# Depthwise 7x7 and 13x13 convolutions by Toeplitz products: one half-block grid of operands in place of two aligned ones

## The edit

Both stages now keep one set of blocks displaced by half a block, `grid`. Partitions 0 to 63 and 64 to 127 of it are written one column of blocks apart, and in the 7x7 stage the quarters of 32 partitions are also written one row of blocks apart. A displaced block and its neighbours at the right, below, and below right hold all that a 7x7 kernel needs, so a channel takes four products (each of all 196 blocks); the 13x13 stage is displaced horizontally only and keeps six. Channels go in pairs: a copy moves both channels of a pair, a DMA loads the taps of both, a wait on the copies serves both. The 7x7 stage copies `grid` by four instructions of 32 partitions, the first on ACT and three on DVE; the 13x13 stage by two of 64 partitions, both on DVE. All taps are copied by DVE, in two instructions a pair. GpSimd only clears the tiles. The row of raw taps of a channel and a partition is 512 elements (552 before) for 7x7 and 640 (792 before) for 13x13, and one padded grid of taps a layer is prepared in place of two.

```diff
-GP = 40
-GROWS = 32
+GP = 32
+GROWS = 28
-RUN = [(rows - 1) * GP + 32 for rows in NROWS]
+NROWS = [16, 20]
+RUN = [rows * GP for rows in NROWS]
...
-    raw = s.sb("raw", [128, U, RUN[turn]])
-    mats = s.sb("mats", [128, R, 2, 24, 16])
-    xc = s.sb("xc", [128, R, IMG, BY, BX])
-    xs = s.sb("xs", [128, R, IMG * BY, BX])
+    CP = C // 2
+    tall = turn == 1
+    rows = 24 if tall else 16
+    held = slice(2, 2 + NROWS[turn]) if tall else slice(0, rows)
+    raw = s.sb("raw", [128, R, 2, RUN[turn]])
+    mats = s.sb("mats", [128, R, 2, 2, rows, 16])
+    grid = s.sb("grid", [128, R, 2, IMG, BY + 1 - turn, BX + 1])
...
+    def toeplitz(b, h):
+        return view(raw[:, b.buf(R), 0, 0:1], [[RUN[turn], 2], [GP, NROWS[turn]], [1, 16]], 16 * h)
+
+    def copies(t, b):
+        pair = bass.ds(t.n * 2, 2)
+        for h in range(2):
+            if tall:
+                at_ = slice(64 * h, 64 * h + 64)
+                yield (grid[at_, b.buf(R), :, :, :, h:h + BX].rearrange("p c i y x -> p c (i y) x"),
+                       X[at_, :, pair].rearrange("p (r x) c -> p c r x", x=BX))
+            else:
+                for v in range(2):
+                    at_ = slice(64 * h + 32 * v, 64 * h + 32 * v + 32)
+                    yield (grid[at_, b.buf(R), :, :, v:v + BY, h:h + BX],
+                           X[at_, :, pair].rearrange("p (i y x) c -> p c i y x", i=IMG, y=BY))
+
+    BY_ACT = 0 if tall else 1
...
         @block.gpsimd
         def _(pool):
-            nc.gpsimd.memset(mats[:, :, :, :, :], 0.0).then_inc(q["cleared"], 1)
-            nc.gpsimd.memset(xs[:, :, :, :], 0.0).then_inc(q["ready"], 1)
...
-                    last = nc.gpsimd.tensor_copy(dst[:, :, h:h + BX - 1], src[:, :, 1 - h:BX - h])
+            nc.gpsimd.memset(grid[:, :, :, :, :, :], 0.0).then_inc(q["cleared"], 1)
+            nc.gpsimd.memset(mats[:, :, :, :, :, :], 0.0).then_inc(q["cleared"], 1)
...
         @block.vector
-                nc.vector.tensor_copy(xc[:, b.buf(R)].rearrange("p i y x -> p (i y x)"), X[:, :, bass.ds(t.n, 1)].rearrange("p b o -> p (b o)"))\
-                    .then_inc(q["xc_ready"], 1)
-                dve.wait_ge(loaded[b.buf(U)], b.turn(U) * 16 + 16)
-                nc.vector.tensor_copy(mats[:, b.buf(R), 0, held, :], toeplitz(b, 0)).then_inc(q["mats_a"], 1)
+                for dst, src in list(copies(t, b))[BY_ACT:]:
+                    last = nc.vector.tensor_copy(dst, src)
+                last.then_inc(q["grid_dve"], 1)
+                dve.wait_ge(loaded[b.buf(R)], b.turn(R) * 16 + 16)
+                for h in range(2):
+                    last = nc.vector.tensor_copy(mats[:, b.buf(R), :, h, held, :], toeplitz(b, h))
+                last.then_inc(q["mats"], 1)
...
         @block.scalar
-                    nc.scalar.activation(mats[:, b.buf(R), 1, held, :], toeplitz(b, 1), ACT.Identity).then_inc(q["mats_b"], 1)
+                    for dst, src in list(copies(t, b))[:BY_ACT]:
+                        last = nc.scalar.activation(dst, src, ACT.Identity)
+                    last.then_inc(q["grid_act"], 1)
...
         @block.tensor
-                src = (xc[:, b.buf(R)], xs[:, b.buf(R)].rearrange("p (i y) x -> p i y x", i=IMG))
-                for i, (oy, sh) in enumerate(((0, 0), (0, 1), (-1, 0), (-1, 1), (1, 0), (1, 1))):
-                    ylo, yhi = max(0, -oy), BY - max(0, oy)
-                    m = mats[:, b.buf(R), sh, 8 * (1 - oy):8 * (1 - oy) + 8, :].rearrange("p r c -> p (r c)")
-                    last = nc.tensor.matmul(ps(b)[:, :, ylo:yhi, :], m, src[sh][:, :, ylo + oy:yhi + oy, :], start=(i == 0), stop=(i == 5))
-                last.then_inc(q["conv"], 1)
+                for c in range(2):
+                    if b.reached(4):
+                        pe.wait_ge(q["result"], b.n * 2 + c - 7)
+                    dst = ps(b, c).rearrange("p (i y x) -> p i y x", i=IMG, y=BY)
+                    if tall:
+                        steps = [(oy, h, 8 * (1 - oy), slice(max(0, -oy), BY - max(0, oy))) for oy in (0, -1, 1) for h in range(2)]
+                    else:
+                        steps = [(1 - v, h, 8 * v, slice(0, BY)) for v in range(2) for h in range(2)]
+                    for i, (oy, h, row, ys) in enumerate(steps):
+                        m = mats[:, b.buf(R), c, h, row:row + 8, :].rearrange("p r c -> p (r c)")
+                        src = grid[:, b.buf(R), c, :, ys.start + oy:ys.stop + oy, 1 - h:1 - h + BX]
+                        last = nc.tensor.matmul(dst[:, :, ys, :], m, src, start=(i == 0), stop=(i == len(steps) - 1))
+                    last.then_inc(q["conv"], 1)
```

More of the change, by code:

```diff
@@ L33, with first_row @@
 KW = 13
-GP = 40
-GROWS = 32
+GP = 32
+GROWS = 28
 GSZ = GROWS * GP
[L37 to L40, removed]
-RUN = [(rows - 1) * GP + 32 for rows in NROWS]
+GR, GC = 13, 23
+NROWS = [16, 20]
+RUN = [rows * GP for rows in NROWS]
+def first_row(i, line):
+    return GR - 6 - line if i else GR - line - (8 if line < 4 else 0)
 class Step:
@@ L158, in prepare @@
     zrow = s.sb("zrow", [CH, KC, HW])
-    padded = [[s.sb(f"pad{i}{h}", [CH, KC, GSZ]) for h in range(2)] for i in range(2)]
+    padded = [s.sb(f"pad{i}", [CH, KC, GSZ]) for i in range(2)]
     loaded, var_ok, inv_ok, zeroed, built, biased, stored, chain, cleared = (
@@ L179, in _ @@
             for i in range(2):
-                for h in range(2):
-                    sp.dma_start(d["taps"][i, h].rearrange("(k p) g -> p k g", k=KC), padded[i][h][:, :, :]).then_inc(stored, 16)
+                sp.dma_start(d["taps"][i].rearrange("(k p) g -> p k g", k=KC), padded[i][:, :, :]).then_inc(stored, 16)
             sp.wait_ge(biased, 1)
             sp.dma_start(d["bias"].rearrange("(k p) -> p k", k=KC), bias[:, :]).then_inc(stored, 16)
-            sp.wait_ge(stored, 16 * (4 * IMG + 4 + 1))
+            sp.wait_ge(stored, 16 * (4 * IMG + 2 + 1))
         @block.gpsimd
@@ L190, in _ @@
             for i in range(2):
-                for h in range(2):
-                    nc.gpsimd.memset(padded[i][h][:, :, :], 0.0).then_inc(cleared, 1)
+                nc.gpsimd.memset(padded[i][:, :, :], 0.0).then_inc(cleared, 1)
             pool.wait_ge(loaded, 16 * nload)
@@ L209, in _ @@
             dve.wait_ge(inv_ok, 1)
-            dve.wait_ge(cleared, 5)
+            dve.wait_ge(cleared, 3)
             then(nc.vector.tensor_tensor(inv[:, :, :], inv[:, :, :], bn[:, 0], ALU.mult))
@@ L221, in _ @@
             for i, (src, n_taps) in enumerate(((w7, 7), (merged, KW))):
[L222 to L233, removed]
+                lo = slice(GR - n_taps // 2, GR + n_taps // 2 + 1), slice(GC - n_taps // 2, GC + n_taps // 2 + 1)
+                for k in range(KC):
+                    grid = padded[i][:, k, :].rearrange("p (r g) -> p r g", g=GP)
+                    flipped = view(src[:, k, 0, 0:1], [[-n_taps, n_taps], [-1, n_taps]], n_taps * n_taps - 1)
+                    then(nc.vector.tensor_copy(grid[:, lo[0], lo[1]], flipped))
             nc.vector.nop().then_inc(built, 1)
@@ L254, in expand @@
     i, h = ih // 2, ih % 2
-    taps = d["taps"][i, h]
-    src = bass.AP(taps.tensor, taps.offset + (RLO[i] + 7 - r) * GP + 7 + group * XGROUP * GSZ, [[GSZ, XGROUP], [-1, 8], [1, RUN[i]]])
+    taps = d["taps"][i]
+    src = bass.AP(taps.tensor, taps.offset + first_row(i, r) * GP + GC - 16 + 8 * h + group * XGROUP * GSZ, [[GSZ, XGROUP], [-1, 8], [1, RUN[i]]])
     first = 64 * h + 8 * r
@@ L1121, in depthwise, with ps @@
     U, HEAD, R, G = 8, 8, 4, 4
-    raw = s.sb("raw", [128, U, RUN[turn]])
-    mats = s.sb("mats", [128, R, 2, 24, 16])
-    xc = s.sb("xc", [128, R, IMG, BY, BX])
-    xs = s.sb("xs", [128, R, IMG * BY, BX])
+    CP = C // 2
[5 more added lines that the diff above has]
+    grid = s.sb("grid", [128, R, 2, IMG, BY + 1 - turn, BX + 1])
     brow = s.sb("brow", [128, C])
     res = s.sb("res", [128, 2, G, NB]) if out is not None else None
-    first = turn * C
-    held = slice(RLO[turn], RLO[turn] + NROWS[turn])
+    first = turn * CP
     stored = s.sems("stored", 2) if out is not None else None
[L1132 to L1136, removed]
+    def ps(b, c):
+        return PS[:, 2 * b.buf(4) + c, 0:NB]
+    def toeplitz(b, h):
[13 more added lines that the diff above has]
+    BY_ACT = 0 if tall else 1
     with nc.Block() as block:
@@ L1145, in body @@
                 b = t.ahead(first)
[L1146 to L1151, removed]
+                if t.reached(R):
+                    sp.wait_ge(q["mats"], b.n - R + 1)
+                sp.dma_start(raw[:, b.buf(R), :, :], wide[bass.ds(t.n * 2, 2)].rearrange("c p g -> p c g")).then_inc(loaded[b.buf(R)], 16)
@@ L1153, in _ @@
+            run_steps(sp, CP, U, HEAD, 0, body)
         @block.gpsimd
         def _(pool):
-            nc.gpsimd.memset(mats[:, :, :, :, :], 0.0).then_inc(q["cleared"], 1)
-            nc.gpsimd.memset(xs[:, :, :, :], 0.0).then_inc(q["ready"], 1)
-            pool.wait_ge(q["ready"], turn + 1)
```

(85 more changed lines are left out.)

## The program it belongs to

```python
# third layer, first operation
y = lax.conv_general_dilated(x, dw_w, window_strides=(1, 1), padding=((3, 3), (3, 3)),
                             feature_group_count=192, ...)          # 7x7
y = y + dw_b[None, :, None, None]
...
# fourth layer: 13x13 and six dilated branches, each with its batch norm, all summed
out = bn_eval(dwconv(x, w_lk, 1), ...)                              # 13x13
for i, (w, r) in enumerate(zip(branch_ws, (1, 1, 2, 3, 4, 5))):
    out = out + bn_eval(dwconv(x, w, r), ...)                       # 5x5, 7x7, 7x7, 3x3, 3x3, 3x3
```

## The kernel as it stood

| | before |
|---|---|
| time, median of 3 runs | 3985.2 us (3978.23 to 3987.84) |
| profiled execution, its own time | 3982.27 us |
| span of its trace | 3980.3 us |
| PE busy | 3620.6 us, 91% |
| DVE busy | 2272.0 us, 57% |
| ACT busy | 1870.2 us, 47% |
| POOL busy | 1454.7 us, 37% |
| 7x7 products, first to last start | 2414.3 to 2781.2 us |
| last product of the 13x13 layer starts | 3976.0 us |

### Its profile

The page is one execution under the profiler, slowest core; times in us unless marked ns, Lnnn a source line. Parts: engine busy times, 40 slices in busy tenths (PEclk is TensorE's granted clock), DMA queues, the critical chain, the costliest instruction groups (busy, mean ns, idle before and its releaser), DMA issues. The chain is left out here.

```text
span 3980.3 us, 104530 instructions
## 1 busy us (share of the span) xinstructions
PE 3620.6 (91%) x32726; PEld 3474.1 (87%) x32726; DVE 2272.0 (57%) x5683; ACT 1870.2 (47%) x5600; POOL 1454.7 (37%) x2721
## 2 busy tenths in 40 slices
PE   2999888989979999999958887999899989999999
PEld 2877777778769999999958887999899989999999
DVE  2666565666654555655658984444799921114444
ACT  1656565656634444444424453444699910003444
POOL 2222222222224444444412224555344423335555
PEclk9999998999989999999978998999899999999999
DMA  2455576730000111111146764554577778887887
GB/s 69 149 165 179 177 244 218 246 108 22 20 19 29 50 50 43 52 48 43 57 112 198 200 187 146 149 149 121 146 198 198 198 234 252 252 253 244 267 267 225
DMA packets 439341, 595.65 MB, mean 150 GB/s; under 512 B 39187, under 2 KB 292885, under 8 KB 439061
## 3 DMA queue, kind: packets, MB, share of 16 engines
q1 hardware_dynamic: 413716, 572.31, 48.3%
q10 hardware_dynamic: 25344, 19.27, 1.5%
HBM read 432.71 MB, written 290.88 MB: 182 GB/s over the span
## 5 line engine op out<-in xcount | busy, mean ns | idle before, releaser
L1237 PE MATMUL PS<-dw_xc,dw_mats 128*128 128x182 f32 (+1 forms) x2304 | 555.0, 322 | 29.1 <-ACT dw_mats L1201 29.1
L1237 PE MATMUL PS<-dw_xs,dw_mats 128*128 128x182 f32 (+1 forms) x2304 | 554.1, 322 | 0.0
L1170 POOL COPY dw_xs<-X 64x168 f32 (+1 forms) x768 | 425.0, 553 | 302.6 <-PE PS L1237 239.0
L1237 PEld LDWEIGHTS PS<-dw_xc,dw_mats 128*128 128x128 f32 x2304 | 402.1, 190 | 29.6 <-issue 29.6
L904 PE MATMUL PS<-mlp_w,mlp_hid 128*128 128x192 f32 x2352 | 414.3, 326 | 0.5 <-ACT mlp_hid L757 0.5
L1237 PEld LDWEIGHTS PS<-dw_xs,dw_mats 128*128 128x128 f32 x2304 | 401.4, 190 | 0.0
L1468 PEld LDWEIGHTS PS<-gain,down_hid 128*128 128x128 f32 x2352 | 383.9, 191 | 4.3 <-DMA down_hid<-scratch_hid 4.3
L1468 PE MATMUL PS<-gain,down_hid 128*128 128x192 f32 x2352 | 384.1, 327 | 3.8 <-DMA down_hid<-scratch_hid 3.8
L904 PEld LDWEIGHTS PS<-mlp_w,mlp_hid 128*128 128x128 f32 x2352 | 378.8, 190 | 0.8 <-ACT mlp_hid L757 0.8
L1201 ACT ACTIVATE dw_mats<-dw_raw 128x224 f32<-128x224 f32 (+1 forms) x384 | 163.7, 426 | 452.0 <-DMA dw_raw<-scratch_wide 421.6
L1184 DVE COPY dw_xc<-X 128x196 f32 (+1 forms) x384 | 148.7, 387 | 393.3 <-PE PS L1237 383.7
(11 more groups left out here) (220 smaller groups left out, 9818.0 us busy)
## 6 DMA issues: line engine op xcount, KB each, us to landing
scratch_wide<-scratch_taps SPq DMA_DIRECT2D x64, 1188.0 KB, 6.8
dw_raw<-scratch_wide SPq DMA_DIRECT2D x192, 396.0 KB, 4.1
scratch_hid<-hid_hid SPq DMA_DIRECT2D x196, 384.0 KB, 3.6
down_hid<-scratch_hid SPq DMA_DIRECT2D x196, 384.0 KB, 4.0
scratch_wide<-scratch_taps SPq DMA_DIRECT2D x64, 828.0 KB, 5.1
dw_raw<-scratch_wide SPq DMA_DIRECT2D x192, 276.0 KB, 2.7
sobel_xu<-scratch_u SPq DMA_DIRECT2D x56, 420.0 KB, 4.2
sobel_xv<-scratch_v SPq DMA_DIRECT2D x56, 420.0 KB, 4.7
```

The costliest lines, as they stand in the source:

```text
L1170: last = nc.gpsimd.tensor_copy(dst[:, :, h:h + BX - 1], src[:, :, 1 - h:BX - h])
L1237: last = nc.tensor.matmul(ps(b)[:, :, ylo:yhi, :], m, src[sh][:, :, ylo + oy:yhi + oy, :], start=(i == 0), stop=(i == 5))
```

## On the chip

New time over old: 0.9687, so faster.

The changed kernel takes 3859.1 us (median of four, 3854.6 to 3868.8) against 3985.5 us before (median of four, 3978.2 to 3987.8): a ratio of 0.9687, 95% interval 0.967 to 0.9704.

What follows compares the result with a forecast made beforehand. TensorE was taken to bound both depthwise stages, with VectorE keeping up narrowly. 3985 - 111 (products) + 7 (small terms) - 3 (taps prepared once) = 3878 us, with a little for VectorE's jitter 3880; range 3866 to 3912.

Steps and rivals of the forecast that it cites:

- The price of the products: 7x7 stage, TensorE: four products of 196 blocks (1.32 us a channel) instead of 1.90 us remove 111 us over 192 channels.
- VectorE would just keep up: 7x7 stage: three strided copies (1.7 us) and two tap copies (0.85) make 2.6 us against 2.64 a pair.
- The slow tap copies before were GpSimd's doing: Tap copies on VectorE: 569 ns median against at least 327 was read as disturbance by GpSimd's copies, which vanish.
- half of the gain would be lost: 7x7 stage: if tap copies don't get faster without GpSimd, VectorE needs about 3 us a pair.
- The 13x13 stage would keep its pace: 13x13 stage: it keeps its six products and should stay at its pace.
- each stage would start some 3 us later: Before each stage's first product: more clearing and a whole pair copied, about +3 us a stage.
- The preparation: Preparation of taps: done once rather than twice, about -3 us.

## Review

### Why the prediction was right in the main and wrong in its size

The main cause is the number of products. TensorE bounds the 7x7 stage and never waits in it, before or after; the change makes four products of 0.33 us a channel in place of six of 0.31 to 0.33, and the stage fell from 366.9 to 257.4 us, 109.5 of the 127.5 us by which the profiled execution got shorter. Making two of the four products a second time, with nothing else touched, put 127.4 us back. Leaving two of the six out in the old layout took 118.3 us away, with all of GpSimd's copies still running. What the prediction got wrong are two terms outside the 7x7 stage, the preparation of the taps and the attention stage; they took the time 7 us below its range.

- **The price of the products** was put at 111 us. Right: 109.5 measured, from first to last product.
- **VectorE would just keep up** with a pair of channels in 2.6 us against TensorE's 2.64. Right, and as narrow as said: its strided copies out of X into `grid` take 603 ns (570 forecast) and its tap copies 424 (430), its pairs start 2.65 us apart, and it is busy 97% of the stage. ScalarE needs 2.05 us a pair where under 2 was said, which binds nothing.
- **The slow tap copies before were GpSimd's doing, and half of the gain would be lost if they stayed slow.** Right in kind: with GpSimd's copies put back beside them the tap copies went from 424 to 564 ns and TensorE waited for VectorE. The size is off twice. The 3 us a pair that the prediction names are 0.36 more than TensorE's 2.64, over 96 pairs 35 us, a third of the gain and not the half that it says. And the strided copies slow as well, from 603 to 746 ns, so that a pair took 3.36 us and 65.6 of the 109.5 us were lost. The Trainium skill says in "SBUF — State Buffer", section "SBUF: two separate sides", that VectorE and GpSimd share a pair of ports, and that a VectorE instruction in a two-port mode or with two inputs and a GpSimd instruction shut each other out of it for their whole length. The trace agrees in kind: both kinds of copy on VectorE lengthen by 0.14 us on average; it doesn't name the mode that they ran in.
- **The 13x13 stage would keep its pace, and each stage would start some 3 us later.** Right: 635 records in 100 us as before (634); from the last product of the stage ahead to the first of its own it is 10.2 us where it was 7.5, and for the 7x7 stage 24.1 where it was 22.3.
- **The preparation was mis-sized: 3 us forecast, 13.9 measured.** The prediction gave 3 us for preparing the taps once rather than twice, without a working, and has no term for the stores of them to DRAM. The attention stage starts only when these have landed. The padded taps went from 3.93 to 1.38 MB; with the old bytes stored again the time from the first store to the attention stage went from 13.0 back to 23.6 us (23.0 before). The other 3.8 us are that the stores start earlier, after less clearing and fewer copies, which is about what the forecast of 3 us covers.
- **The attention stage was left out: 0 forecast, 8.2 us measured.** The change shortens the rows that 128 DMAs write beside it, from 129 to 111 thousand KB. The prediction has no term for what transfers cost the stage that they run beside. With these DMAs moved out of it the stage fell by 48.3 us: 19.6 are shorter pauses of TensorE, and about 29 (an estimate) that its clock was less often at the lower level (1.2 GHz) behind them. By bytes, an estimate, that makes 8.0 us for the share that the change took away. With the old row lengths put back the stage took 1058.8 us. In seven traces with these DMAs it took 1054.7 to 1059.2 us with the old row lengths (three, mean 1057.6) and 1043.5 to 1054.6 with the new (four, mean 1049.0), so 8 us is a mean that a single trace can hide.

The two missed terms are 10.9 and 8.2 us: 19 of the 21 by which the forecast of 3880 us was too high.

### What to carry to other kernels

Price a cut in products by start-to-start times on the engine that never waits; that term was right to 2 us. Then follow the bytes, even where no engine seems to need them: the stores waited for at the end of the preparation lay on the path in full, and transfers that only ran beside attention still cost it 48 us. And when work leaves GpSimd for VectorE, price VectorE's copies both with and without GpSimd beside them.

### What the runs showed of the hardware

- GpSimd's copies lengthen every kind of copy on VectorE in this stage by about 0.14 us: contiguous taps 424 to 564 ns, strided blocks 603 to 746 ns. GpSimd's own copies of the same 64 x 168 elements last 604 ns on average beside the new copies, 553 in the kernel before and 528 there with four products in place of six, though spans on GpSimd are rough.
- An SBUF to SBUF copy of 392 float32 elements read 768 bytes apart takes 603 ns on VectorE with 32 partitions and 607 with 64; one of 512 elements in runs of 16 takes 424, and one of 640 takes 491. On ScalarE the strided copy takes 842.
- DMAs from DRAM to DRAM that no engine waits for cost attention 48.3 us of 1051.0. They lengthen pauses that TensorE makes anyway at a fixed place, 14 times in the stage (29.3 us in all without them, 48.9 with). All of the stage's time at the lower clock lies right behind such pauses: behind ten of the ten of 3.6 to 4.7 us in the changed kernel, and behind five of the 18 of 1.8 to 2.4 us in it and in the kernel without the DMAs. The loop of the stage goes over twelve blocks in a pass, and its 15 passes jump back 14 times, as often as TensorE pauses; the trace also has a queue that moves instructions (218 packets, 3.57 MB). The Trainium skill says in "Runtime: NRT & Kernel Launch", section "Instruction fetch mechanics", that a taken branch out of the pages at hand has to wait for its target to be fetched by DMA. The pauses agree with that (2.1 us each in a quiet stage, 3.5 to 3.8 beside the DMAs); that they are such fetches was not tried by a run of its own.
